# Last routed layer: the low parts of the down weights move from VectorE to GpSimd

## The chip, the cores and the metric

One core of a Trainium2 chip runs the whole program in one launch. The metric is the device time of that launch in microseconds (us). Five engines have queues of their own and meet through semaphores: TensorE (PE in the rows, its weight loads PEld), VectorE (DVE), ScalarE (ACT), GpSimd (POOL) and SyncE (SP), which here issues nearly all DMAs.

## The reference

The model is a small perceiver of two layers: cross attention, a mixing block and a routed feed-forward layer, and then the same kinds again in other forms. The change lies in the last part, a routed feed-forward layer over x of 2 x 128 tokens and 256 features. It has 32 experts of width 176 and a shared one of width 352:

```python
    scores = jax.nn.sigmoid(xf @ w_router)
    # 4 of 8 groups, then 6 of 32 experts by scores + corr_bias
    combine = jnp.zeros((T, E)).at[jnp.arange(T)[:, None], topk_idx].add(topk_w)
    g = jnp.einsum('th,ehm->etm', xf, gate_w)
    u = jnp.einsum('th,ehm->etm', xf, up_w)
    eo = jnp.einsum('etm,emh->eth', jax.nn.silu(g) * u, down_w)
    routed = jnp.einsum('te,eth->th', combine, eo)
    shared = jax.nn.silu(xf @ sh_gate_w) * (xf @ sh_up_w) @ sh_down_w
```

All experts are computed for all tokens; the combine weight is zero where an expert is not chosen.

## The kernel before, in words

**Products in three parts.** The large products run on TensorE in a rounded format, so each operand is split into a high part (the value rounded, names that end in H) and a low part (value minus high part, names that end in L). A product is H·H + H·L + L·H, three matmuls (`product3`, L1753 to L1755 in the trace). High parts of weights are copies made by ScalarE; low parts are subtractions, `tensor_tensor` with the weights and the high part as inputs, both in SBUF.

**The steps of the last layer.** There are 17 steps: step 0 is the shared expert (width 384 after padding), each of steps 1 to 16 takes two experts (2 x 176 = 352 columns). Four steps make a turn in which 8 x 176 hidden columns are cut into 11 blocks of 128: the first step of a turn takes 2 blocks through the down projection, the other three take 3 (`BLOCKS`). In step s TensorE does, in this order: gate and up of step s+1 for token half 0; the transposes of the hidden h of step s (L1893); gate and up of step s+1 for half 1; the down products of step s, which wait for the low part of the down weights (`dnL_ready`) and for the low part of the transposed h (`hTL_ready`).

**Who feeds it.** In step s ScalarE does the silu of gate s+1, half 0 (L839), the copies hTH of the transposed h (L844), the silu of half 1, the high part guH of the gate and up weights of step s+3 (L793), and the high part dnH of the down weights of step s+2 (L848), which waits until the down products of step s are done, since two buffers alternate. VectorE does the hidden product h of step s+1, half 0 (L1348, two instructions), then the low parts hTL (L1358, one for each half), then h of half 1, and then dnL of step s+2 (`split_down`, L1293). GpSimd only forms guL (L546), one instruction of 128x1408 each step.

**Ahead of the steps.** After attention the row statistics are formed; GpSimd raises the variances to the power -1/2 (L436, rstd), VectorE normalises x into xn (L1170), TensorE turns it and does the router product, VectorE copies and splits the turned x (L1093, L1178, L1180) and, before the change, forms dnL of steps 0 and 1, then runs the chain of small routing operations (L1305 to L1336) that ends in `comb`, then h of step 0 (L1343). TensorE meanwhile does gate and up of step 0, and needs h of half 0 before it goes on with step 1, whose output takes the same PSUM buffers.

**Queues.** Order on each engine is the order of the code. SyncE loads, for each step of the loop, first the gate and up weights of four steps later once `guL_ready` says that the old ones are used (L407), then the down weights once `dnL_ready` says so (L418). The loops are hardware loops of four steps.

Of the kernel before, what the change touches and what calls it, by code (L numbers as in the profile page):

```python
# [6 lines left out]
F32 = mybir.dt.float32  # L7
# [4 lines left out]
P = 128  # L12
# [13 lines left out]
E1, M1 = 32, 176  # L26
CH = 2
CW = CH * M1
IT = 8
NCH = IT // CH  # L30
BLOCKS = [(0, 2), (2, 5), (5, 8), (8, 11)]
SHW = 384
# [66 lines left out]
def perceiver(nc, a, out):  # L99
# [4 lines left out]
    def at(name, shape, offset, dtype=F32):  # L104
        n = 4
        for s in shape[1:]:
            n *= s
        assert base + offset + n <= nc.sbuf_usable_end, name
        return nc.alloc_sbuf_tensor_at(name, shape, dtype, offset=base + offset)
# [9 lines left out]
    def sem(name):  # L119
        return ctx.enter_context(nc.semaphore(name))  # L120
# [12 lines left out]
    with ctx:  # L133
# [53 lines left out]
            for n, w, offset in (("w0H", 2 * D, 0), ("w0L", 2 * D, 4), ("d0H", D, 8), ("d0L", D, 10)))  # L187
# [15 lines left out]
        dn1 = at("dn1", [P, NB, D], AT_S1 + 22 * KB)  # L203
        gush = at("gush", [P, KD, 2 * SHW], AT_S1 + 33 * KB)
        dnsh = at("dnsh", [P, SHW // P, D], AT_S1 + 39 * KB)
# [5 lines left out]
        dnH, dnL = ([at(f"{n}{i}", [P, SHW // P, D], AT_MASK + (2 * i + j) * 3 * KB, F32R) for i in range(2)]  # L211
                    for j, n in enumerate(("dnH", "dnL")))
# [8 lines left out]
        def late(name, *shape):  # L221
# [121 lines left out]
        guH_ready, guL_ready, dnH_ready, dnL_ready, xH_ready, xL_ready = (  # L343
            sem(n) for n in ("guH_ready", "guL_ready", "dnH_ready", "dnL_ready", "xH_ready", "xL_ready"))
# [81 lines left out]
        def _(pool):  # L426
# [8 lines left out]
            def rsqrt(dst, src, n):  # L435
                return nc.gpsimd.tensor_tensor(dst, src, halfneg[:, 0:n], ALU.pow)  # L436
# [106 lines left out]
            def gate_up_low(step, par, src, width):  # L543

                pool.wait_ge(guH_ready, step + 1)
                nc.gpsimd.tensor_tensor(guL[par][:, :, 0:width], src[:], guH[par][:, :, 0:width].bitcast(F32),  # L546
                                        ALU.subtract).then_inc(guL_ready, 1)

            gate_up_low(0, 0, gush, 2 * SHW)
            gate_up_low(1, 1, gu1[0], 2 * CW)  # L550
            pool.wait_ge(var_ready, 8)
            rsqrt(rstd[:, 0:B], var[:, 0:B], B).then_inc(rstd_ready, 1)
            for c in range(1, NCH):
                gate_up_low(c + 1, (c + 1) % 2, gu1[c], 2 * CW)
            with pool.Fori(1, E1 // IT) as i:
                for c in range(NCH):
                    gate_up_low(NCH * i + c + 1, (c + 1) % 2, gu1[c], 2 * CW)


        @block.scalar  # L560
# [331 lines left out]
        def _(dve):  # L892
# [30 lines left out]
            c = dve_step(nc.vector.tensor_scalar(sig[:, 1:2], sig[:, 0:1], 1.0, None, ALU.add))  # L923
            d = dve_step(nc.vector.tensor_tensor(qkn[:], cols[:, 0:1], cols[:, 1:2], ALU.mult))
            dve.wait_ge(dve_step.sem, c)
            c = dve_step(nc.vector.reciprocal(sig[:, 2:3], sig[:, 1:2]))
# [144 lines left out]
            n = NG - 1  # L1071
            for j in range(NT // 2 + 1, NT):
                dve.wait_ge(exp_done, n * NT + j + 1)
                c = dve_step(nc.vector.tensor_tensor(M[:], S[:, j - 1, :] if j == NT // 2 + 1 else M[:], S[:, j, :], ALU.add))
# [33 lines left out]
            for b in range(B):  # L1108
                c = dve_step(nc.vector.tensor_scalar(xn[:, b, :], x[:, b, :], mv[:, b, 0:1], rstd[:, b:b + 1],
                                                     ALU.subtract, ALU.mult))  # L1110
# [8 lines left out]
            c = dve_step(nc.vector.tensor_scalar(lin[:, 0, :, 0], cols[:, 2:4], sig[:, 3:4], None, ALU.mult))  # L1119
# [21 lines left out]
            for b in range(B):  # L1141
                dve.wait_ge(dve_step.sem, d - 1 + b)
                c = dve_step(nc.vector.reciprocal(yden[:, b, :], yden[:, b, :]))
# [23 lines left out]
            def normalise_x(n, nx):  # L1167
                norm_stats(x, n)
                for b in range(B):
                    last = nc.vector.tensor_scalar(xn[:, b, :], x[:, b, :], mv[:, b, 0:1], rstd[:, b:b + 1],  # L1170
                                                   ALU.subtract, ALU.mult)
                last.then_inc(xn_ready, 1)
                copy_turned(nx)

            def split_tokens(high, low, n):

                flat = lambda t: t[:].rearrange("p k n -> p (k n)")
                nc.vector.tensor_copy(flat(high), ps[2][:]).then_inc(xH_ready, 1)  # L1178
                dve.wait_ge(xH_ready, n)
                nc.vector.tensor_tensor(flat(low), ps[2][:], flat(high).bitcast(F32), ALU.subtract).then_inc(xL_ready, 1)  # L1180
# [52 lines left out]
            for b in range(B):  # L1233
                c = dve_step(nc.vector.scalar_tensor_tensor(out=yt[:, b, :], in0=x[:, b, :], scalar=rstd[:, b:b + 1],
                                                            in1=summ[:, b, :], op0=ALU.mult, op1=ALU.add))
            dve.wait_ge(dve_step.sem, c)
            row_stats_eps(yt)
            for b in range(B):
                c = dve_step(nc.vector.scalar_tensor_tensor(out=hx[:, b, :], in0=yt[:, b, :], scalar=mv[:, b, 0:1],
                                                            in1=rows[:, 1, :], op0=ALU.subtract, op1=ALU.mult))  # L1240
            dve.wait_ge(dve_step.sem, c)
            dve.wait_ge(rstd_ready, 6)
            for b in range(B):
                c = dve_step(nc.vector.scalar_tensor_tensor(out=x[:, b, :], in0=hx[:, b, :], scalar=rstd[:, b:b + 1],
                                                            in1=xn[:, b, :], op0=ALU.mult, op1=ALU.add))
# [41 lines left out]
            add_to_x(7)  # L1287


            def down_low(step, par, src, n):  # L1290

                dve.wait_ge(dnH_ready, step + 1)
                nc.vector.tensor_tensor(dnL[par][:, 0:n], src, dnH[par][:, 0:n].bitcast(F32),  # L1293
                                        ALU.subtract).then_inc(dnL_ready, 1)

            def split_down(step, c):
                lo, hi = BLOCKS[c]
                down_low(step, (c + 1) % 2, dn1[:, lo:hi], hi - lo)

            normalise_x(8, 6)  # L1300
            split_tokens(xH, xL, 2)
            down_low(0, 0, dnsh[:], SHW // P)
            split_down(1, 0)
            dve.wait_ge(exp1_done, 1)
            then(nc.vector.tensor_scalar(sc1[:, 0], sc1[:, 0], 1.0, None, ALU.add))  # L1305
            then(nc.vector.reciprocal(sc1[:, 1], sc1[:, 0]))
# [12 lines left out]
            for b in range(B):  # L1319
                then(nc.vector.max(top1[:, b, :], gsc1[:, b, :]))  # L1320
                then(nc.vector.memset(top1[:, b, 4:8], -BIG))
                c = dve_step(nc.vector.match_replace(gre1[:, b, :], top1[:, b, :], gsc1[:, b, :], -BIG))
# [7 lines left out]
            for b in range(B):  # L1330
                then(nc.vector.max(top1[:, 2 + b, :], msk1[:, 0, b, :]))
                then(nc.vector.memset(top1[:, 2 + b, 6:8], -BIG))
                c = dve_step(nc.vector.match_replace(msk1[:, 1, b, :], top1[:, 2 + b, :], msk1[:, 0, b, :], -BIG))
# [4 lines left out]
            def products6(step, e, batches=range(B)):  # L1338

                for b in batches:  # L1340
                    dve.wait_ge(silu6_done, B * step + b + 1)
                    if e is None:
                        last = nc.vector.tensor_tensor(h6[:, b, IT * M1 - SHW:IT * M1], ps[2 * b + 1][:, 0:SHW],  # L1343
                                                       sg6[:, b, :], ALU.mult)
                    else:
                        chunk, first = e
                        for j in range(CH):
                            last = nc.vector.scalar_tensor_tensor(  # L1348
                                out=h6[:, b, chunk * CW + j * M1:chunk * CW + (j + 1) * M1],
                                in0=ps[2 * b + 1][:, j * M1:(j + 1) * M1], scalar=comb[:, b, column(first + j)],  # L1350
                                in1=sg6[:, b, j * M1:(j + 1) * M1], op0=ALU.mult, op1=ALU.mult)
                    last.then_inc(h6_ready, 1)

            def turned6(step, n):

                for b in range(B):
                    dve.wait_ge(hTH_ready, B * step + b + 1)
                    nc.vector.tensor_tensor(hTL[:, b, 0:n, :].rearrange("p k t -> p (k t)"), ps[4 + b][:, 0:n * P],  # L1358
                                            hTH[:, b, 0:n, :].rearrange("p k t -> p (k t)").bitcast(F32),
                                            ALU.subtract).then_inc(hTL_ready, 1)  # L1360

            def step6(step, n, e, dn_next=None):

                if e:
                    products6(step + 1, e, range(1))
                turned6(step, n)
                if e:
                    products6(step + 1, e, range(1, B))
                if dn_next is not None:
                    split_down(step + 2, dn_next)  # L1370

            products6(0, None)
            dve.wait_ge(comb_ready, 1)
            step6(0, SHW // P, (0, 0), 1)
            with dve.Fori(0, E1 // IT - 1) as i:
                for c in range(NCH):
                    step6(NCH * i + c + 1, BLOCKS[c][1] - BLOCKS[c][0], ((c + 1) % NCH, IT * i + CH * (c + 1)),
                          (c + 2) % NCH)
            for c in range(NCH):
                step6(E1 // CH - NCH + c + 1, BLOCKS[c][1] - BLOCKS[c][0],  # L1380
                      (c + 1, E1 - IT + CH * (c + 1)) if c < NCH - 1 else None, c + 2 if c + 2 < NCH else None)
            add_to_x(9)


# [615 lines left out]
```

## Time and profile before

| | |
|---|---|
| Time, median of 3 runs | 705.76 us (704.71 to 707.58) |
| The profiled execution, its own time | 706.24 us |
| Its span, first to last instruction | 704.4 us |
| Mean granted TensorE clock | 0.985 |
| TensorE busy, share of span | 644.5 us, 91% |
| VectorE | 489.9 us, 70% |
| ScalarE | 320.5 us, 46% |
| GpSimd | 351.6 us, 50% |

1.84 us of the profiled execution lie outside its span. The steps of the last layer fill about the last 125 us of the span, from 580 to 704 us. Busy shares are means over stages with different limits; what the change is worth is read from that last stage.

### The profile page before, as it was taken

The page shows a single profiled execution, that of the slowest core. Times are in us where ns is not written, and L with a number is a line of the kernel's source. Part 1 is how long each engine was busy: PE and PEld are TensorE (multiplying, and loading weights), DVE is VectorE, ACT ScalarE, POOL GpSimd, SP SyncE. Part 2 cuts the span into 40 slices and gives each one's busy share as a digit, 9 for nine tenths or more (in the row PEclk, how much of TensorE's full clock was granted, in tenths as well). Part 3 has the DMA queues.
Part 4 walks back from the last instruction along what each step waited for, and adds up shares of the span by engine and source line. Part 5 has one row for each costly group of instructions (what it writes and reads, how often), then busy time and mean ns, then how long its engine had stood idle before and what let it go on. Part 6 is the DMA issues. An engine that isn't in the chain of part 4 may idle for free.

```text
span 704.4 us, 9464 instructions
## 1 busy us (share of the span) xinstructions
PE 644.5 (91%) x3206; PEld 486.7 (69%) x3206; DVE 489.9 (70%) x851; ACT 320.5 (46%) x731; POOL 351.6 (50%) x244
## 2 busy tenths in 40 slices
PE   7898998999979999999999589899779989999997
PEld 5556556667666676767666368778646668989997
DVE  4577888788867878878788341566576746675764
ACT  2455834818246280734705041255125634555552
POOL 3557797897758686675855030152100303445450
PEclk9999999999999999999999899999999999999999
DMA  9700000001000041000300450700700101545400
GB/s 315 252 1 1 0 1 1 1 0 31 1 0 2 1 177 62 1 0 1 135 1 1 182 221 0 299 1 0 287 27 0 42 1 57 173 141 179 149 0 16
DMA packets 12377, 48.62 MB, mean 69 GB/s; under 512 B 1840, under 2 KB 2224, under 8 KB 11184
## 3 DMA queue, kind: packets, MB, share of 16 engines
q1 hardware_dynamic: 11632, 46.79, 18.0%
q10 hardware_dynamic: 704, 1.32, 0.6%
q8 instruction: 22, 0.36, 0.2%
q14 instruction: 19, 0.16, 0.1%
HBM read 47.84 MB, written 0.26 MB: 68 GB/s over the span
## 4 chain that ended last, share of the span: by engine, by line
PE 66%; DVE 12%; POOL 8%; ACT 6%; issue 5%; DMA 1%; DVEq 0%; SPq 0%; POOLq 0%; ACTq 0%
PE ps L1526 12%; PE ps L1753 6%; PE ps L1755 5%; PE ps L1754 5%; POOL psums L474 5%; PE ps L1689 4%; PE ps L1514 3%; PE ps L1515 3%; PE ps L1513 3%; PE ps L1736 2%; PE ps L1567 2%; PE ps L1434 2%; PE ps L1496 2%; PE ps L1650 2%; PE ps L1467 1%
## 5 line engine op out<-in xcount | busy, mean ns | idle before, releaser
L474 POOL TENSOR_TENSOR psums<-psums,S 128x512 f32<-128x512 f32 x104 | 135.4, 1302 | 13.9
L1526 PE MATMUL ps<-S,V 128*128 128x512 f32 x256 | 128.3, 592 | 0.0
L975 DVE SCALAR_TENSOR_TENSOR S<-ps,krstd,maskT 128x512 f32<-128x512 f32 x128 | 95.8, 750 | 44.4 <-PE ps L1515 36.0
L1513 PE MATMUL ps<-QH,KH 128*128 128x512 f32 x128 | 92.4, 722 | 0.8 <-DVE S L975 0.8
L1001 DVE TENSOR_TENSOR S<-S,ps 128x512 f32<-128x512 f32 x128 | 78.9, 681 | 7.5 <-PE ps L1539 7.5
L546 POOL TENSOR_TENSOR guL<-gu,guH 128x1408 fp32r<-128x1408 f32 x16 | 51.5, 3219 | 64.3 <-ACT guH L793 64.3
L643 ACT ACTIVATE S<-S 128x512 f32<-128x512 f32 x128 | 72.9, 638 | 1.1 <-DVE S L1001 1.1
L965 DVE TENSOR_TENSOR ps<-ps,S 128x512 f32<-128x512 f32 x104 | 71.6, 689 | 0.0
L458 POOL TENSOR_TENSOR KL<-K,KH 128x512 fp32r<-128x512 f32 x32 | 44.6, 1401 | 42.5 <-ACT K L580 28.9
L1526 PEld LDWEIGHTS ps<-S,V 128*128 128x128 f32 x256 | 46.7, 189 | 15.3 <-issue 6.5
L1293 DVE TENSOR_TENSOR dnL<-dn,dnH 128x768 fp32r<-128x768 f32 (+1 forms) x16 | 37.0, 2310 | 29.1 <-ACT dnH L848 29.1
L436 POOL TENSOR_TENSOR rstd<-var,halfneg 128x2 f32<-128x2 f32 (+1 forms) x8 | 6.7, 843 | 92.3 <-DVE var L904 62.4
L1514 PE MATMUL ps<-QL,KH 128*128 128x512 f32 x128 | 50.8, 397 | 0.0
L1515 PE MATMUL ps<-QH,KL 128*128 128x512 f32 x128 | 50.6, 396 | 0.0
L614 ACT ACTIVATE QH<-QF 128x512 fp32r<-128x512 f32 x8 | 5.0, 630 | 95.0 <-PE ps L1515 95.0
L1753 PE MATMUL ps<-guH,xH 128*128 128x352 f32 (+1 forms) x136 | 46.1, 339 | 1.8 <-DVE h L1343 1.6
L1754 PE MATMUL ps<-guL,xH 128*128 128x352 f32 (+1 forms) x136 | 44.6, 328 | 0.0
L1755 PE MATMUL ps<-guH,xL 128*128 128x352 f32 (+1 forms) x136 | 44.6, 328 | 0.0
L1513 PEld LDWEIGHTS ps<-QH,KH 128*128 128x128 f32 x128 | 24.4, 191 | 25.4 <-issue 23.2
L1514 PEld LDWEIGHTS ps<-QL,KH 128*128 128x128 f32 x128 | 24.5, 191 | 23.5 <-issue 23.3
L436 POOL TENSOR_TENSOR krstd<-kvar,halfneg 128x8 f32<-128x8 f32 x16 | 28.5, 1781 | 21.7 <-DVE kvar L958 21.7
L577 ACT ACTIVATE K<-ps,wkvF 128x512 f32<-128x512 f32 x32 | 22.0, 687 | 36.9 <-PE ps L1496 15.3
(260 smaller groups left out, 1615.5 us busy)
## 6 DMA issues: line engine op xcount, KB each, us to landing
gu<-in_gu SPq DMA_DIRECT2D x16, 704.0 KB, 4.4
w<-in_w SPq DMA_DIRECT2D x1, 4608.0 KB, 13.6
dn<-in_down SPq DMA_DIRECT2D x12, 384.0 KB, 3.2
ctxF<-in_ctxT SPq DMA_DIRECT2D x8, 512.0 KB, 12.3
wo<-in_wo SPq DMA_DIRECT2D x2, 2048.0 KB, 13.5
d<-in_d SPq DMA_DIRECT2D x1, 2304.0 KB, 18.7
wsw<-in_wsw SPq DMA_DIRECT2D x1, 2048.0 KB, 7.4
wq<-in_wq SPq DMA_DIRECT2D x1, 2048.0 KB, 10.7
```

Source lines behind the costliest of these rows:

```text
L474: nc.gpsimd.tensor_tensor(psums[n % 2][:], S[:, 0, :] if j == 1 else psums[n % 2][:], S[:, j, :], ALU.add).then_inc(psum_step, 1)
L643: nc.scalar.activation(S[:, j, :], S[:, j, :], ACT.Exp).then_inc(exp_done, 1)
L965: nc.vector.tensor_tensor(M[:] if j == NT - 1 else MB[:], S[:, 0, :] if j == 1 else MB[:], S[:, j, :], ALU.max).then_inc(max_step, 1)
L975: nc.vector.scalar_tensor_tensor(out=S[:, j, :].rearrange("p (h q) -> p h q", h=GH), in0=SC[j % 3][:].rearrange("p (h q) -> p h q", h=GH), ...
L1001: nc.vector.tensor_tensor(S[:, j, :], S[:, j, :], MB[:], ALU.subtract).then_inc(sub_done, 1)
L1513: mm(SC[j % 3][:], KH[:, keys], QH[:], start=True, stop=False)
L1514: mm(SC[j % 3][:], KH[:, keys], QL[:], start=False, stop=False)
L1515: mm(SC[j % 3][:], KL[:, keys], QH[:], start=False, stop=True).then_inc(s_done, 1)
L1526: last = mm(PO[:], V[n // 2 % 2][:, j, n % 2, :], S[:, j, :], start=(j == 0), stop=(j == NT - 1))
L1753: mm(dst, lH, rH, start=(start and k == 0), stop=False, skip_group_check=True)
L1754: mm(dst, lH, rL, start=False, stop=False, skip_group_check=True)
L1755: last = mm(dst, lL, rH, start=False, stop=(stop and k == len(pairs) - 1), skip_group_check=True)
```

## The change

GpSimd forms all 17 low parts of the down weights, and VectorE none. On GpSimd each stands behind the gate and up part of the following step: rstd, dnL 0, guL 2, dnL 1, guL 3, dnL 2, and so on to guL 16, dnL 15, dnL 16. Nothing else is edited; the semaphores are the same, so SyncE's and TensorE's waits on `dnL_ready` now look at GpSimd.

```diff
@@ gpsimd
+            def down_low(step, par, src, n):
+
+                pool.wait_ge(dnH_ready, step + 1)
+                nc.gpsimd.tensor_tensor(dnL[par][:, 0:n], src, dnH[par][:, 0:n].bitcast(F32),
+                                        ALU.subtract).then_inc(dnL_ready, 1)
+
+            def down_block(step, c):
+                lo, hi = BLOCKS[c]
+                down_low(step, (c + 1) % 2, dn1[:, lo:hi], hi - lo)
+
             gate_up_low(0, 0, gush, 2 * SHW)
             gate_up_low(1, 1, gu1[0], 2 * CW)
             pool.wait_ge(var_ready, 8)
             rsqrt(rstd[:, 0:B], var[:, 0:B], B).then_inc(rstd_ready, 1)
+            down_low(0, 0, dnsh[:], SHW // P)
             for c in range(1, NCH):
                 gate_up_low(c + 1, (c + 1) % 2, gu1[c], 2 * CW)
+                down_block(c, c - 1)
             with pool.Fori(1, E1 // IT) as i:
                 for c in range(NCH):
                     gate_up_low(NCH * i + c + 1, (c + 1) % 2, gu1[c], 2 * CW)
+                    down_block(NCH * i + c, (c + NCH - 1) % NCH)
+            down_block(E1 // CH, NCH - 1)
@@ vector
-            def down_low(step, par, src, n):
-
-                dve.wait_ge(dnH_ready, step + 1)
-                nc.vector.tensor_tensor(dnL[par][:, 0:n], src, dnH[par][:, 0:n].bitcast(F32),
-                                        ALU.subtract).then_inc(dnL_ready, 1)
...
             normalise_x(8, 6)
             split_tokens(xH, xL, 2)
-            down_low(0, 0, dnsh[:], SHW // P)
-            split_down(1, 0)
             dve.wait_ge(exp1_done, 1)
...
-            def step6(step, n, e, dn_next=None):
+            def step6(step, n, e):
 
                 if e:
                     products6(step + 1, e, range(1))
                 turned6(step, n)
                 if e:
                     products6(step + 1, e, range(1, B))
-                if dn_next is not None:
-                    split_down(step + 2, dn_next)
```

GpSimd's queue ahead of its loop, before: behind the third group of rstd stand the two low parts that are made during attention, the last rstd, and the gate and up parts of steps 2 to 4.

```order
L436 TENSOR_TENSOR rstd<-var,halfneg 128x2 x3
L546 TENSOR_TENSOR guL_128<-gush,guH_126 128x1536
L546 TENSOR_TENSOR guL_129<-gu_117,guH_127 128x2x704
L436 TENSOR_TENSOR rstd<-var,halfneg 128x2
L546 TENSOR_TENSOR guL_128<-gu_118,guH_126 128x2x704
L546 TENSOR_TENSOR guL_129<-gu_119,guH_127 128x2x704
L546 TENSOR_TENSOR guL_128<-gu_120,guH_126 128x2x704
```

The same place after the change:

```order
L546 TENSOR_TENSOR guL_129<-gu_117,guH_127 128x2x704
L436 TENSOR_TENSOR rstd<-var,halfneg 128x2
L552 TENSOR_TENSOR dnL_132<-dnsh,dnH_130 128x768
L546 TENSOR_TENSOR guL_128<-gu_118,guH_126 128x2x704
L552 TENSOR_TENSOR dnL_133<-dn_121,dnH_131 128x512
L546 TENSOR_TENSOR guL_129<-gu_119,guH_127 128x2x704
L552 TENSOR_TENSOR dnL_132<-dn_121,dnH_130 128x768
L546 TENSOR_TENSOR guL_128<-gu_120,guH_126 128x2x704
L552 TENSOR_TENSOR dnL_133<-dn_121,dnH_131 128x768
```

dnL of step 0 now stands directly behind the last rstd, for which VectorE's xn waits; the other three come one behind each guL.

VectorE's queue where the steps begin, before (the splits of x, then dnL of steps 0 and 1, then the first of the routing operations):

```order
L1093 COPY xnT<-ps 128x512
L1178 CAST xH<-ps 128x512
L1180 TENSOR_TENSOR xL<-ps,xH 128x512
L1293 TENSOR_TENSOR dnL_132<-dnsh,dnH_130 128x768
L1293 TENSOR_TENSOR dnL_133<-dn_121,dnH_131 128x512
L1305 TENSOR_SCALAR sc_140<-sc_140 128x64
```

and after the change:

```order
L1107 COPY xnT<-ps 128x512
L1192 CAST xH<-ps 128x512
L1194 TENSOR_TENSOR xL<-ps,xH 128x512
L1307 TENSOR_SCALAR sc_140<-sc_140 128x64
L1308 RECIPROCAL sc_140<-sc_140 128x64
```

The routing operations follow the split directly.

VectorE's last steps, before (steps 13 to 15, behind the loop):

```order
L1348 SCALAR_TENSOR_TENSOR h_124<-ps,comb,sg_125 128x176 x2
L1358 TENSOR_TENSOR hTL<-ps,hTH 128x256 x2
L1348 SCALAR_TENSOR_TENSOR h_124<-ps,comb,sg_125 128x176 x2
L1293 TENSOR_TENSOR dnL_133<-dn_121,dnH_131 128x768
L1348 SCALAR_TENSOR_TENSOR h_124<-ps,comb,sg_125 128x176 x2
L1358 TENSOR_TENSOR hTL<-ps,hTH 128x384 x2
L1348 SCALAR_TENSOR_TENSOR h_124<-ps,comb,sg_125 128x176 x2
L1293 TENSOR_TENSOR dnL_132<-dn_121,dnH_130 128x768
```

and after the change:

```order
L1350 SCALAR_TENSOR_TENSOR h_124<-ps,comb,sg_125 128x176 x2
L1360 TENSOR_TENSOR hTL<-ps,hTH 128x256 x2
L1350 SCALAR_TENSOR_TENSOR h_124<-ps,comb,sg_125 128x176 x4
L1360 TENSOR_TENSOR hTL<-ps,hTH 128x384 x2
```

The dnL that stood between h of half 1 and the next step's h of half 0 is gone, so h and hTL of a step wait for nothing on VectorE but their own inputs.

## Rows read from the trace of the kernel before

**Rows 1.** Line L1753 after 545 us: TensorE idle until hTL (us, times).

```profile
  DVE hTL L1358: 4.9, 9
```

**Rows 2.** TensorE's timeline, steps 1, 14, 15: start us, us, engine, line.

```profile
599.68 0.36 PE L1753 MATMUL ps<-dnH,hTH 128*128 128x256 f32 x1 [0.54 <-DVE hTL L1358]
...
687.64 0.32 PE L1755 MATMUL ps<-guH,xL 128*128 128x352 f32 x1
688.80 0.36 PE L1753 MATMUL ps<-dnH,hTH 128*128 128x256 f32 x1 [0.84 <-DVE hTL L1358]
...
691.02 0.33 PE L1753 MATMUL ps<-guH,xH 128*128 128x352 f32 x1
...
695.36 0.32 PE L1755 MATMUL ps<-guH,xL 128*128 128x352 f32 x1
695.52 0.28 PE L1753 MATMUL ps<-dnH,hTH 128*128 128x256 f32 x1
```

**Rows 3.** Timelines of POOL, DVE and ACT in the same steps.

```profile
683.53 3.23 POOL L546 TENSOR_TENSOR guL<-gu,guH 128x1408 fp32r<-128x1408 f32 x1 [3.63 <-ACT guH L793]
...
684.45 3.13 DVE L1293 TENSOR_TENSOR dnL<-dn,dnH 128x768 fp32r<-128x768 f32 x1 [1.52 <-ACT dnH L848]
687.50 0.70 DVE L1348 SCALAR_TENSOR_TENSOR h<-ps,comb,sg 128x176 f32<-128x176 f32 x2
688.12 1.00 DVE L1358 TENSOR_TENSOR hTL<-ps,hTH 128x384 fp32r<-128x384 f32 x2
...
692.16 0.96 DVE L1293 TENSOR_TENSOR dnL<-dn,dnH 128x768 fp32r<-128x768 f32 x1 [2.42 <-ACT dnH L848]
...
694.27 1.01 DVE L1358 TENSOR_TENSOR hTL<-ps,hTH 128x384 fp32r<-128x384 f32 x2
...
685.42 0.46 ACT L839 ACTIVATE sg<-ps 128x352 f32<-128x352 f32 x1 [1.01 <-PE ps L1755]
```

**Rows 4.** GpSimd's low parts elsewhere, by line: ns min/median/max.

```profile
L482 POOL TENSOR_TENSOR ctxL<-ctxF,ctxH x8: 2352/2372/2395, 57.5 to 192.8; 128x1024 fp32r<-128x1024 f32 x8
...
L458 POOL TENSOR_TENSOR KL<-K,KH x32: 1262/1288/4988, 12.2 to 334.4; 128x512 fp32r<-128x512 f32 x32
```

**Rows 5.** Timelines: POOL and DVE in step 0, ACT, SP's queue.

```profile
588.29 3.22 POOL L546 TENSOR_TENSOR guL<-gu,guH 128x1408 fp32r<-128x1408 f32 x1 [11.46 <-ACT guH L793]
...
590.75 0.71 DVE L1348 SCALAR_TENSOR_TENSOR h<-ps,comb,sg 128x176 f32<-128x176 f32 x2 [2.45 <-ACT sg L839]
...
691.28 0.85 ACT L848 ACTIVATE dnH<-dn 128x768 fp32r<-128x768 f32 x1 [2.82 <-PE ps L1755]
...
666.53 0.33 SPq L418 DMA_DIRECT2D dn<-in_down  x1
```

**Rows 6.** Timelines of POOL, DVE, PE ahead of step 0.

```profile
576.13 0.70 POOL L436 TENSOR_TENSOR rstd<-var,halfneg 128x2 f32<-128x2 f32 x1 [18.32 <-DVE var L904]
...
576.87 0.73 DVE L1170 TENSOR_SCALAR xn<-xres,mv,rstd 128x256 f32<-128x256 f32 x2 [0.81 <-POOL rstd L436]
...
580.28 0.95 DVE L1293 TENSOR_TENSOR dnL<-dnsh,dnH 128x768 fp32r<-128x768 f32 x1
581.15 0.68 DVE L1293 TENSOR_TENSOR dnL<-dn,dnH 128x512 fp32r<-128x512 f32 x1
581.75 0.19 DVE L1305 TENSOR_SCALAR sc<-sc 128x64 f32<-128x64 f32 x1
...
587.98 0.40 PE L1753 MATMUL ps<-guH,xH 128*128 128x352 f32 x1 [1.57 <-DVE h L1343]
```

**Rows 7.** Timelines of POOL and DVE in the cross attention.

```profile
57.47 2.35 POOL L482 TENSOR_TENSOR ctxL<-ctxF,ctxH 128x1024 fp32r<-128x1024 f32 x1
...
58.51 1.35 DVE L945 TENSOR_SCALAR qvar<-qss 128x4 f32<-128x4 f32 x1
```

**Rows 8.** 1 us stretches: length, PE busy (x), clock, DMA share, GB/s.

```profile
581.00:582.00 1.00, 1.00 (x4) 0.50 0.00 0
...
400.00:401.00 1.00, 0.00 (x0) 0.50 0.94 406
```

More of the change, by code:

```diff
@@ L1287, in _ @@
             add_to_x(7)
-            def down_low(step, par, src, n):
-                dve.wait_ge(dnH_ready, step + 1)
-                nc.vector.tensor_tensor(dnL[par][:, 0:n], src, dnH[par][:, 0:n].bitcast(F32),
-                                        ALU.subtract).then_inc(dnL_ready, 1)
-            def split_down(step, c):
-                lo, hi = BLOCKS[c]
-                down_low(step, (c + 1) % 2, dn1[:, lo:hi], hi - lo)
             normalise_x(8, 6)
             split_tokens(xH, xL, 2)
-            down_low(0, 0, dnsh[:], SHW // P)
-            split_down(1, 0)
             dve.wait_ge(exp1_done, 1)
@@ L1368, in step6 @@
                     products6(step + 1, e, range(1, B))
-                if dn_next is not None:
-                    split_down(step + 2, dn_next)
             products6(0, None)
             dve.wait_ge(comb_ready, 1)
-            step6(0, SHW // P, (0, 0), 1)
+            step6(0, SHW // P, (0, 0))
             with dve.Fori(0, E1 // IT - 1) as i:
                 for c in range(NCH):
-                    step6(NCH * i + c + 1, BLOCKS[c][1] - BLOCKS[c][0], ((c + 1) % NCH, IT * i + CH * (c + 1)),
-                          (c + 2) % NCH)
+                    step6(NCH * i + c + 1, BLOCKS[c][1] - BLOCKS[c][0], ((c + 1) % NCH, IT * i + CH * (c + 1)))
             for c in range(NCH):
                 step6(E1 // CH - NCH + c + 1, BLOCKS[c][1] - BLOCKS[c][0],
-                      (c + 1, E1 - IT + CH * (c + 1)) if c < NCH - 1 else None, c + 2 if c + 2 < NCH else None)
+                      (c + 1, E1 - IT + CH * (c + 1)) if c < NCH - 1 else None)
             add_to_x(9)
```

## The prediction

> **What bounds the kernel now.** I read the page's busy shares first, then the chain that ended last, then for the last stage the timeline of each engine, and the waits of TensorE's lines. TensorE is busy 91% of the span, and in the steps of the last layer it is nearly always at work, so only its stalls there can be won. For the down products' first matmul the view by line says what they are: 4.9 us of idle in 9 cases, all until VectorE's hTL [rows 1]. The last of the nine, 0.94 us, belongs to step 16, which has no gate and up left to cover the transposes; the others are the change's to win.
>
> The timeline shows how long such a stall really is. In step 14 the last gate matmul starts at 687.64 and the first down matmul at 688.80, 1.16 us later; in step 15 the same pair stands at 695.36 and 695.52, 0.16 apart [rows 2]. So the stall costs 1.00 us, not the 0.84 that the row gives as idle, and the restarted matmul takes 0.36 instead of 0.28 us: 0.08 more. Why step 14 stalls is seen on the other engines [rows 3]: GpSimd's guL runs from 683.53 to 686.76. VectorE's dnL starts inside it at 684.45 and ends at 687.58, 3.13 us for what takes 0.96 when GpSimd is idle (692.16). Behind it stand h (687.50) and hTL (688.12), although their silu was done at 685.88. Nothing but dnL held them. A subtraction of two SBUF tensors on VectorE thus makes no headway until GpSimd's has ended (687.58 is 0.82 after 686.76, less than its own 0.96).
>
> **The change, part by part.**
>
> *Steps 1 to 14: 15 dnL leave VectorE.* I measured the distance between last gate matmul and first down matmul in every step and took 0.16 off. Eleven steps have more: 0.70 (the stall that begins before 599.68 [rows 2]), 0.57, 0.30, 0.32, 0.96, 0.34, 0.29, 0.99, 0.35, 0.28 and 1.00, together 6.10 us. Eleven restarts of 0.08 add 0.9. Together 7.0 us. What is late next: without dnL, h starts when the silu ends. In step 15 that path, with dnL over early, ends with both hTL at 695.28 [rows 3], and the first half's hTL is ready by 694.8; TensorE asks for it at 695.52 [rows 2]. That is 0.7 us of slack in a step of three blocks, and a step of two blocks has shorter transposes and hTL. So I take all 7.0 back and no new stall. h and hTL read one operand from PSUM, and h of 590.75 took 0.71 us while guL ran from 588.29 to 591.51 [rows 5], the same as 0.70 without it, so a busier GpSimd doesn't stretch them.
>
> *The same dnL on GpSimd.* GpSimd's subtractions of two SBUF tensors take 1.29 us for 512 columns and 2.37 for 1024 [rows 4], 3.22 for 1408; between the first two, 768 columns come to 1.8 us and 512 to 1.3. GpSimd's load is then 3.2 + 1.8 = 5.0 us in a step of about 6.4 (TensorE's matmuls of four steps last 25.7). Its idle ahead of a guL was 3.63 us before [rows 3], so 1.8 fit. dnH is done before guL ends (dnL could start at 684.45, guL ended at 686.76), so GpSimd doesn't wait between the two; dnL of a step is then ready at about 688.6 instead of 687.58, one us later, and it is needed a whole step later, at 695.52. guL itself stays where it is: the one that ended at 686.76 was read first at 691.02 [rows 2, 3], 4.3 us of slack. Cost nothing. If the cover went, each us of lateness beyond 4.3 would come through once a step.
>
> *Queues passed.* SyncE's load of down weights waits for dnL, and the load of the next gate and up weights stands behind it. Both come about 1 us later in the loop. The last of them was issued at 666.53 and its copy by ScalarE came at 691.28 [rows 5], 25 us later. The first waits for dnL of step 1, which moves from 581.8 to behind guL 2, about 592.8; its data is used in step 5, more than 20 us later. Nothing. The address registers that GpSimd's loop now computes are hidden in its idle time.
>
> *Ahead of the steps.* VectorE's two dnL, from 580.28 to the routing operations at 581.75, go: 1.47 us off a chain whose end, h of step 0, TensorE awaits for 1.57 us before 587.98 [rows 6]. If nothing else moved, this stall would shrink by 1.47. But dnL 0 now stands right behind rstd on GpSimd, and its dnH was made before the statistics. So it starts at about 576.85, together with VectorE's xn (576.87), and lasts to 578.65. Is xn held by it? At 58.51 a `tensor_scalar` of VectorE with one SBUF input and 4 columns took 1.35 us and ended at 59.86, when GpSimd's subtraction ended at 59.82 [rows 7]; its usual time is 0.17. xn is a `tensor_scalar` from SBUF to SBUF too. I take it that xn, or at least its second half, gets through only when dnL 0 is over: its end moves from 577.60 to about 579.2 (578.65 + 0.73, less 0.14 of start that lies under the wait as with dnL above). All of TensorE's and VectorE's work up to step 1 hangs on xn: +1.6. Less 1.47, this part comes to +0.1. The two ends: -1.5 if xn isn't held, +0.1 if it is; the second is nearer to the row of 58.51.
>
> By the Trainium skill ("SBUF — State Buffer", Who interferes with whom) VectorE and GpSimd share a port pair, which `tensor_scalar` takes in its two-port modes and a two-input SBUF operation takes against a GpSimd operation that reads SBUF; the second to issue blocks fully. The rows of dnL and of 58.51 agree, and for xn the rule speaks for the +0.1 rather than the -1.5.
>
> **The sum.** 706.24 (profiled execution) - 7.0 + 0.1 = 699.3 us. The median of the runs is 0.5 below the profiled one, so against it the same sum gives 698.8; I say 699.2.
>
> **The rivals.**
> 1. *xn is not held.* For it: xn has pointer scalars and 256 columns, and no row shows such an operation beside a GpSimd one. Then both parts gain: 706.24 - 7.0 - 1.5 = 697.7.
> 2. *The longer idle costs clock.* TensorE had half the granted clock (1.2 of 2.4 GHz) at 581 us, after the idle behind attention, as it had at 400 us behind a longer idle [rows 8]. With xn held, the idle at 580 grows by 1.6 us, and the half clock may last longer. Gate and up of step 0 would run at half throughout: 24 matmuls, 0.32 apart instead of the 0.17 of full clock, are 7.7 us from 582.1 on, ending at 589.8 instead of about 588: +1.7, so 701.0. Against it: only a part of the idle is new, and router and gate matmuls fill the rest.
> 3. *The stalls stay in part,* because something that I take as early (silu, hTH) is late once TensorE is faster. If half remains: 706.24 - 3.5 + 0.1 = 702.8, no change that can be told. Against it: steps 15 and four others have no stall with VectorE's path as it is.
> 4. *Slower: GpSimd becomes the bound.* Its order is fixed, so a slow dnL delays every guL. A GpSimd subtraction of 512 columns once took 4.99 us where 1.29 is usual [rows 4], beside a long VectorE operation. If dnL took 5.0 in each step, the load would be 8.2 against 6.4: 1.8 us in each of some 14 steps, 25 us, near 724. It decides from about 3.7 us a dnL, twice my estimate (3.2 of load to fill, and 7.0 / 14 = 0.5 more to eat the gain). Against it: VectorE has no two-SBUF operation left in the steps.
>
> **How the numbers follow.** The forecast (xn held, all stalls gone) 0.50; rival 1 0.28; rival 2 0.09; rival 3 0.06; rival 4 0.03; others 0.04. The likeliest gives 699.2. Around each case the runs scatter by about 1 us (704.71 to 707.58 before). The range takes in rivals 1 and 2 with this scatter and ends short of 702.8: 696.7 to 702.2. About 0.5%, 3.5 us or 702.2, is what a measurement of this kernel can tell from no change: faster 0.91, within 0.06, slower 0.03.
>
> **What would show it.** dnL on GpSimd near 1.8 us and 1.3 us; first down matmul 0.16 us behind the last gate matmul in all of steps 1 to 15, and of TensorE's waits for hTL only step 16's 0.9 left; guL followed by dnL without a gap, then idle of about 1.5 us; xn ending near 579.2 (or at 577.6: rival 1) and dnL 0 from 576.85. The prediction is wrong if dnL on GpSimd takes over 3 us, if TensorE waits for guL or dnL anywhere, or if hTL is still late with nothing ahead of it.

## The result

The changed kernel took 703.81 us (median of 20 runs, 696.82 to 708.64); the kernel before, run beside it on the same chips, 709.29 us (20 runs, 703.84 to 713.87). The ratio is 0.9922, with a 95% interval of 0.9895 to 0.9948: 5.5 us or 0.8% faster. Here and below the medians are of all runs, while the ratios leave out slow ones, runs more than 1.5% above the fastest of their kernel (two of the 20 of the changed kernel). I had forecast 699.2 us (696.7 to 702.2). The sign and the mechanism were right; the time fell above the range, and the gain was 5.5 us where the sum had 6.9.

The profiled execution of the changed kernel took 706.47 us, more than the 706.24 of the one before. The traces show why that comparison misleads. From the page of the changed kernel, engines and granted clock:

```profile
span 704.7 us, 9455 instructions
PE 649.3 (92%) x3206; PEld 491.5 (70%) x3206; DVE 455.7 (65%) x834; ACT 320.1 (45%) x731; POOL 380.0 (54%) x261
...
PEclk9999999999999999999999889999999998999999
```

VectorE lost 34 us of busy time, GpSimd gained 28. The rstd that starts the last layer ran at 576.13 us before [rows 6]; in this execution it starts at 582.37, though nothing ahead of it is changed. Summed over 1 us stretches, TensorE had spent 17.1 us at half clock (1.2 of 2.4 GHz) up to there in the trace before, and 30.7 us in this one. So I compare from rstd on. To the last down matmul's start it is 125.41 us before (701.54 - 576.13) and 119.42 after (701.79 - 582.37): 5.99 us less, which agrees with the 5.5 of the runs.

**The steps.** From the first gate matmul of step 1 to the last down matmul it is 113.56 us before and 106.54 after: 7.02 us less. Who waited for whom after the change, from 590 us on (us in total, times, longest):

```profile
DVE h L1350 <- ACT sg L853: 64.4, 32, 3.5
...
POOL guL L546 <- ACT guH L807: 32.3, 15, 12.2
...
POOL dnL L552 <- ACT dnH L862: 2.2, 1, 2.2
...
PE ps L1752 <- DVE hTL L1360: 0.9, 1, 0.9
```

TensorE's nine waits for hTL [rows 1] are down to one, that of step 16. VectorE now waits for the silu, and from step 1 on TensorE waits for VectorE in step 16 alone. In all of steps 0 to 15 the first down matmul starts 0.15 to 0.16 us behind the last gate and up matmul. Part of GpSimd's timeline, one instruction to a row:

```profile
672.13 3.21 POOL L546 TENSOR_TENSOR guL<-gu,guH 128x1408 fp32r<-128x1408 f32 x1 [1.62 <-ACT guH L807]
675.30 1.30 POOL L552 TENSOR_TENSOR dnL<-dn,dnH 128x512 fp32r<-128x512 f32 x1
678.77 3.22 POOL L546 TENSOR_TENSOR guL<-gu,guH 128x1408 fp32r<-128x1408 f32 x1 [2.18 <-ACT guH L807]
681.95 1.85 POOL L552 TENSOR_TENSOR dnL<-dn,dnH 128x768 fp32r<-128x768 f32 x1
685.22 3.22 POOL L546 TENSOR_TENSOR guL<-gu,guH 128x1408 fp32r<-128x1408 f32 x1 [1.41 <-ACT guH L807]
```

dnL follows guL without a gap, in 1.30 and 1.85 us, and once the steps run evenly the idle time behind it is 0.9 to 2.2 us, where GpSimd's idle time ahead of a guL was 3.63 [rows 3].

**Ahead of the steps.** GpSimd's and VectorE's timelines after the change:

```profile
582.37 0.69 POOL L436 TENSOR_TENSOR rstd<-var,halfneg 128x2 f32<-128x2 f32 x1 [18.32 <-DVE var L918]
583.03 1.80 POOL L552 TENSOR_TENSOR dnL<-dnsh,dnH 128x768 fp32r<-128x768 f32 x1
...
583.10 2.20 DVE L1184 TENSOR_SCALAR xn<-xres,mv,rstd 128x256 f32<-128x256 f32 x2 [0.81 <-POOL rstd L436]
...
589.01 0.20 DVE L1307 TENSOR_SCALAR sc<-sc 128x64 f32<-128x64 f32 x1 [0.94 <-ACT sc L890]
```

xn took 0.73 us [rows 6] and now takes 2.20, until 0.47 us after GpSimd's dnL 0 has ended. The view by line splits it:

```profile
L1184 DVE TENSOR_SCALAR xn<-xres,mv,rstd x2: 401/1141/1881, 583.1 to 584.9; 128x256 f32<-128x256 f32 x2
```

The first instruction takes 1.88 us, the second 0.40. Step 1's first gate matmul then starts 12.88 us after rstd (595.25), against 11.85 before (587.98). So this part lost 1.03 us, not 0.1. TensorE's timeline and the granted clock show the rest of it: the router's eight matmuls, and 1 us stretches (length, PE busy, clock, DMA share, GB/s).

```profile
586.80 1.92 PE L1688 MATMUL ps<-router,xnT 128*128 128x32 f32 x8 [0.79 <-DVE xnT L1107]
```

```profile
586.00:587.00 1.00, 0.21 (x2) 0.81 0.00 0
587.00:588.00 1.00, 1.00 (x6) 0.50 0.00 0
...
592.00:593.00 1.00, 1.00 (x5) 0.50 0.00 0
593.00:594.00 1.00, 1.00 (x7) 0.78 0.00 0
```

The clock is low from 586.6 to 593.4, 6.8 us; before it was low for 3.4 us, and the router had been done by then. Here the router runs at half clock, and VectorE waits 0.94 us for the exponential of its result before the routing operations can start. What step 1 waits for is the end of that chain, h of step 0, but by little. VectorE's h and TensorE's last matmul of step 0's gate and up and first of step 1, after the change:

```profile
594.55 0.55 DVE L1345 TENSOR_TENSOR h<-ps,sg 128x384 f32<-128x384 f32 x1
...
594.85 0.34 PE L1754 MATMUL ps<-guH,xL 128*128 128x384 f32 x1
595.25 0.40 PE L1752 MATMUL ps<-guH,xH 128*128 128x352 f32 x1
```

h ends at 595.10, and step 1 starts 0.15 us later. TensorE had done gate and up of step 0 partly at half clock: its last matmul starts 0.40 us ahead of step 1, where 0.17 is the usual distance, so only about 0.2 us were left there.

### The profile page after: what moved, and what is told of

The parts are those of the page before. It is cut to its first block, busy times and chain, and to the rows that moved or that the text cites. A ratio compares the mean times of both kernels' runs of the same rounds, so it can differ in the third digit from the quotient of the medians.

```text
span 704.7 us, 9455 instructions
## 1 busy us (share of the span) xinstructions
PE 649.3 (92%) x3206; PEld 491.5 (70%) x3206; DVE 455.7 (65%) x834; ACT 320.1 (45%) x731; POOL 380.0 (54%) x261
## 4 chain that ended last, share of the span: by engine, by line
PE 71%; DVE 10%; POOL 8%; ACT 5%; issue 4%; DMA 1%; SPq 0%; DVEq 0%; POOLq 0%; ACTq 0%
PE ps L1525 12%; PE ps L1752 7%; PE ps L1754 6%; PE ps L1753 6%; POOL psums L474 5%; PE ps L1688 5%; PE ps L1513 3%; PE ps L1512 3%; PE ps L1514 3%; PE ps L1735 2%; PE ps L1566 2%; PE ps L1495 2%; PE ps L1433 2%; PE ps L1649 2%; PE ps L1466 1%
## 5 line engine op out<-in xcount | busy, mean ns | idle before, releaser
L1350 DVE SCALAR_TENSOR_TENSOR h<-ps,comb,sg 128x176 f32<-128x176 f32 x64 | 22.7, 397 | 64.4 <-ACT sg L853 64.4
L1753 PE MATMUL ps<-guL,xH 128*128 128x352 f32 (+1 forms) x136 | 44.8, 329 | 0.0
```

Source lines behind the costliest of these rows:

```text
L1753: mm(dst, lH, rL, start=False, stop=False, skip_group_check=True)
```

## The experiments

The times are medians of the runs, and each ratio is to the kernel before, run beside it on the same chip. The medians of different rows can't be compared with each other: beside the experiments the kernel before had a median of 710.14 us on one chip (for rows 3 to 6 of the table) and of 706.36 us on another (for the last four). "Ahead" is the time from rstd to the first gate matmul of step 1, "steps" the time from there to the last down matmul's start, "low" the half-clock time within both, all from the one profiled execution of each kernel.

| kernel | ratio (95%) | median us | ahead | steps | low |
|---|---|---|---|---|---|
| before | 1 | 709.29 | 11.85 | 113.56 | 3.4 |
| changed | 0.9922 (0.9895 to 0.9948) | 703.81 | 12.88 | 106.54 | 6.8 |
| dnL 0 ahead of rstd | 0.9842 (0.9783 to 0.9901) | 698.06 | 10.62 | 106.58 | 3.4 |
| first two on VectorE | 0.9899 (0.9855 to 0.9942) | 702.06 | 11.84 | 106.58 | 3.4 |
| only the first two moved | 1.0024 (0.9987 to 1.0061) | 711.82 | 12.88 | 113.56 | 6.8 |
| all on VectorE, other place | 0.9885 (0.9831 to 0.9940) | 700.61 | 11.85 | 106.56 | 3.4 |
| longer hold | 0.9914 (0.9873 to 0.9955) | 699.94 | 12.05 | 106.58 | 0 |
| dnL 0 in pieces (1 run) | | 701.04 | 10.96 | 106.58 | 3.4 |
| dnL twice (1 run) | | 699.56 | 12.89 | 106.59 | 6.8 |
| dnL 0 ahead and hold | 0.9899 (0.9853 to 0.9944) | 700.85 | 10.64 | 108.16 | 3.4 |

**dnL 0 ahead of rstd.**

```diff
+            down_low(0, 0, dnsh[:], SHW // P)
             pool.wait_ge(var_ready, 8)
             rsqrt(rstd[:, 0:B], var[:, 0:B], B).then_inc(rstd_ready, 1)
-            down_low(0, 0, dnsh[:], SHW // P)
```

> The changed kernel, with dnL of step 0 ahead of the last rstd on GpSimd instead of right behind it. Theory (the shared SBUF port): GpSimd does it in its idle time behind attention, xn's two instructions are back to 0.73 us, and the stretch from the start of rstd to gate and up of step 1 shrinks from 12.9 us in the changed kernel (11.85 before) to about 10.3, since VectorE's 1.47 us of dnL stay gone: 2.5 us better than the changed kernel where the clock is low as long as there, 1.5 where it is not; about 8.5 us, 1.2%, faster than before. Rival (xn was late for another reason, such as a late rstd): xn stays at 2.2 us and the time is that of the changed kernel, 5.5 to 6 us faster than before.

GpSimd's and VectorE's timelines of this kernel:

```profile
573.51 1.82 POOL L552 TENSOR_TENSOR dnL<-dnsh,dnH 128x768 fp32r<-128x768 f32 x1 [15.27 <-ACT dnH L862]
576.56 0.70 POOL L436 TENSOR_TENSOR rstd<-var,halfneg 128x2 f32<-128x2 f32 x1 [1.23 <-DVE var L918]
...
577.29 0.73 DVE L1184 TENSOR_SCALAR xn<-xres,mv,rstd 128x256 f32<-128x256 f32 x2 [0.81 <-POOL rstd L436]
```

Step 1 starts 10.62 us after rstd, 2.26 earlier than in the changed kernel, near the 2.5 expected. xn is not held once no GpSimd subtraction runs beside it. By its trace (10.62 + 106.58 us) this is the fastest kernel of the study. Its ratio, 0.984, is the lowest too, but its interval overlaps those of the other kernels that gain, the changed kernel's barely. TensorE still waits 0.51 us for h of step 0 here, where it waited 1.57 before [rows 6].

**First two on VectorE.** The changed kernel, with the old lines for steps 0 and 1 (VectorE's two helpers of before come back with them):

```diff
-            down_low(0, 0, dnsh[:], SHW // P)
...
-                down_block(c, c - 1)
+                if c > 1:
+                    down_block(c, c - 1)
@@ vector
             split_tokens(xH, xL, 2)
+            down_low(0, 0, dnsh[:], SHW // P)
+            split_down(1, 0)
```

> The changed kernel, with dnL of steps 0 and 1 back on VectorE, ahead of the routing; the other 15 stay on GpSimd. Theory: the steps keep the whole gain (from gate and up of step 1 to the last down matmul 106.5 us, 113.6 before), and the part ahead is that of before, 11.85 us from rstd: 7.0 us faster than before, 1 us better than the changed kernel. Rival (the part ahead pays too, as 1.47 us less on VectorE's chain): 1.5 us slower than the changed kernel, 4.5 us faster than before.

The steps keep the whole gain and the part ahead is that of before. By the trace it is 1.0 us better than the changed kernel; the two intervals of the ratio overlap, so the runs alone don't tell them apart.

**Only the first two moved.** The kernel before, with `down_low(0, ...)` behind rstd and `down_block(1, 0)` behind guL 2 on GpSimd, without VectorE's dnL of steps 0 and 1, and in VectorE's `down_low`:

```diff
+                dve.wait_ge(dnL_ready, step)
                 dve.wait_ge(dnH_ready, step + 1)
```

> The kernel before, with only dnL of steps 0 and 1 on GpSimd (step 0 right behind rstd, step 1 behind the gate and up part of step 2). The first dnL left on VectorE also waits for the second, so that the count stays in order. Theory: xn's two instructions take 2.2 us again, the part ahead takes 0.1 to 1.0 us more than before, by how long the clock is low; the steps are those of before, 113.6 us: same time or 1 us slower. Rival (less work on VectorE's chain is a gain): 1.5 us faster.

xn takes 2.2 us again, the part ahead 12.88, the steps 113.56, to 0.01 us those of the changed kernel and of before. The two halves of the change are thus told apart and add up: +1.03 and -7.02. The ratio, 1.0024 (0.9987 to 1.0061), agrees with +1.03 us (1.0015) and excludes the rival's gain of 1.5 (0.998).

**All on VectorE, in another place.**

```diff
                 turned6(step, n)
+                if dn_next is not None:
+                    split_down(step + 1, dn_next)
                 if e:
                     products6(step + 1, e, range(1, B))
-                if dn_next is not None:
-                    split_down(step + 2, dn_next)
...
```

The calls of `step6`, which name the blocks, are shifted by one step to match.

> The kernel before, all dnL on VectorE, but dnL of step s+2 is formed a step later, between hTL and h of half 1 of step s+1, where GpSimd is idle. Theory: what held hTL was that VectorE waits for GpSimd's guL with dnL in hand; dnL then takes 0.96 us, there is no stall ahead of the down matmuls, and the steps take 106.5 us as in the changed kernel; the part ahead is that of before: 7.0 us faster than before, 1 us better than the changed kernel. Rival (VectorE has too much to do, and the gain needs the work off it): dnL again takes 2 to 3 us or delays h of half 1, TensorE waits for h ahead of the transposes, and less than half of the 7.0 us is gained.

VectorE's and GpSimd's timelines of this kernel around one dnL:

```profile
627.50 0.74 DVE L1358 TENSOR_TENSOR hTL<-ps,hTH 128x256 fp32r<-128x256 f32 x2
628.16 0.95 DVE L1293 TENSOR_TENSOR dnL<-dn,dnH 128x768 fp32r<-128x768 f32 x1
629.21 0.71 DVE L1348 SCALAR_TENSOR_TENSOR h<-ps,comb,sg 128x176 f32<-128x176 f32 x2
...
623.97 3.21 POOL L546 TENSOR_TENSOR guL<-gu,guH 128x1408 fp32r<-128x1408 f32 x1 [3.43 <-ACT guH L793]
630.41 3.22 POOL L546 TENSOR_TENSOR guL<-gu,guH 128x1408 fp32r<-128x1408 f32 x1 [3.22 <-ACT guH L793]
```

dnL stands between two guL and takes 0.95 us; no dnL in the kernel takes more (0.68 to 0.95 in all 16 of the steps). The steps take 106.56 us. So the 7 us were never VectorE's load: they were the time in which VectorE stood with dnL in hand until GpSimd's guL was over. Seen from the last gate and up matmul of a step, dnL starts about 3 us later than it did before. Moving the work to the other engine and moving it 3 us along the same queue are worth the same in the steps.

**Longer hold.** `PAUSES[5]` from 12 to 18 filler calls ahead of the turn of xn, in the changed kernel.

> The changed kernel with 18 instead of 12 filler matmul calls on TensorE ahead of the turn of xn (1.4 us more work in a stretch where it would idle, nothing waits for them longer than for xn). Theory (the clock adds to xn's delay): TensorE's idle before the turn is as short as in the kernel before, so the clock is low for about 3.4 us at the most behind it, not 6.9; the router matmuls (1.92 us in the changed kernel, 1.06 before) are at full clock, the routing starts 0.9 us earlier, and gate and up of step 1 starts 12.0 us after rstd instead of 12.9; about 0.9 us better than the changed kernel. Rival (xn's delay alone makes the 1.0 us): still 12.9.

Step 1 starts 12.05 us after rstd, as expected. The router takes 1.08 us, and the clock stays at 1.00 from rstd to the end:

```profile
580.15 0.66 PE L1681 MATMUL ps<-consts,xn 128*128 128x128 f32 x4 [0.79 <-DVE xn L1184]
581.59 1.08 PE L1688 MATMUL ps<-router,xnT 128*128 128x32 f32 x8 [0.79 <-DVE xnT L1107]
...
589.20 0.40 PE L1752 MATMUL ps<-guH,xH 128*128 128x352 f32 x1 [1.83 <-DVE h L1345]
```

This splits the +1.03: 0.20 remain with the clock at full (12.05 - 11.85), near the +0.1 of the sum, and 0.83 are the half clock under the router. The first routing operation starts 5.81 us after rstd here, 6.64 in the changed kernel and 5.62 before, and from there to step 1 it is 6.23 to 6.25 us in all ten kernels, so the whole difference is made ahead of the routing. The 0.20 are about +1.47 for xn and -1.28 for the two dnL: VectorE no longer has them in hand, but the routing now stands 0.04 us behind the exponential of the router's result. The gain is seen in the trace alone; the ratio, 0.9914, doesn't tell this kernel from the changed one.

**dnL 0 in pieces.**

```diff
-            down_low(0, 0, dnsh[:], SHW // P)
+            pool.wait_ge(dnH_ready, 1)
+            nc.gpsimd.tensor_tensor(dnL[0][:, 0:1], dnsh[:, 0:1], dnH[0][:, 0:1].bitcast(F32), ALU.subtract)
+            pool.wait_ge(xn_ready, 6)
+            nc.gpsimd.tensor_tensor(dnL[0][:, 1:3], dnsh[:, 1:3], dnH[0][:, 1:3].bitcast(F32),
+                                    ALU.subtract).then_inc(dnL_ready, 1)
```

> The changed kernel with dnL of step 0 in two pieces: one of three blocks (128x256) right behind rstd, the other two once xn is done. Theory (xn waits for exactly the GpSimd subtraction that is ahead of it): the first piece takes 0.7 us instead of 1.8, so xn's first instruction takes 0.8 instead of 1.88 us and the two together 1.1 instead of 2.2. Rival (a fixed delay behind rstd): still 2.2.

The first piece takes 0.72 us, xn's first instruction 0.81, as this view by line shows (longest of the two), where the whole dnL 0 of 1.80 us made it 1.88:

```profile
L1188 DVE TENSOR_SCALAR xn<-xres,mv,rstd x2: 401/604/806, 579.6 to 580.3; 128x256 f32<-128x256 f32 x2
```

In these two traces xn's delay follows the length of the GpSimd instruction that it starts behind; with none there, as in the first experiment, it is gone.

**dnL twice.** In GpSimd's `down_low`, for steps 1 to 16 (`scratch` is a buffer that nobody reads, `dnsh0` the source of step 0):

```diff
+                if src is not dnsh0:
+                    nc.gpsimd.tensor_tensor(scratch[par][:, 0:n], src, dnH[par][:, 0:n].bitcast(F32), ALU.subtract)
```

> The changed kernel, in which GpSimd does each subtraction of steps 1 to 16 twice, the first time into a buffer that nobody reads: 3.6 us of dnL a step, the 3.7 at which the prediction put the point where the gain is lost. Theory: GpSimd's load is 6.9 us against 6.4 a step, it falls behind by 0.5 us a step, which first eats guL's slack of 3 to 4 us; TensorE waits for guL in the last steps alone, and the steps take 106.5 to 110 us. Rival (the prediction's sum without the slack): 0.5 us in each of 14 steps, 113.5 us, the time of before.

GpSimd now works without idle time, guL directly behind the second dnL. Its timeline, and TensorE's first reading of the last guL:

```profile
661.68 3.27 POOL L548 TENSOR_TENSOR guL<-gu,guH 128x1408 fp32r<-128x1408 f32 x1
664.88 1.87 POOL L557 TENSOR_TENSOR scratch<-dn,dnH 128x768 fp32r<-128x768 f32 x1
666.67 1.88 POOL L558 TENSOR_TENSOR dnL<-dn,dnH 128x768 fp32r<-128x768 f32 x1
668.46 3.28 POOL L548 TENSOR_TENSOR guL<-gu,guH 128x1408 fp32r<-128x1408 f32 x1
...
680.95 3.27 POOL L548 TENSOR_TENSOR guL<-gu,guH 128x1408 fp32r<-128x1408 f32 x1
...
684.53 0.32 PE L1759 MATMUL ps<-guL,xH 128*128 128x352 f32 x1
```

Yet the steps take 106.59 us, as before the doubling. A period of four steps takes GpSimd 26.1 us (642.38 to 668.46) and TensorE about 25.7, so it falls behind by 0.1 us a step, not 0.5: one step in four has two blocks only, and this the expectation had left out. But it does fall behind: a guL was ready 1.76 us before TensorE read it at the start of the loop and only 0.31 us at its end (684.22 to 684.53), against 2.8 to 3.8 us in the changed kernel once its steps run evenly. So twice the present dnL is already slightly too much for GpSimd, and the loop ends about three steps before TensorE would have to wait.

**dnL 0 ahead and hold.** The first experiment's kernel, with 14 filler calls ahead of the turn and 5 behind it.

> The first experiment's kernel (dnL of step 0 ahead of rstd) with 14 instead of 12 filler calls ahead of the turn of xn and 5 behind it, while VectorE copies the turned x: TensorE idles less than 1 us at a time there. Theory: the clock doesn't fall in the last 130 us, gate and up of step 0 takes 4.1 us instead of 5.6; but step 1 waits for h, behind the chain of routing operations on VectorE, so it starts only 0.1 to 0.2 us earlier than the 10.6 us after rstd: at most 0.3 us better than that kernel. Rival (gate and up of step 0 is what ends last there): 1.2 us better.

The first half came true: gate and up of step 0 ran at full clock, and step 1 still started 10.64 us after rstd, so the chain of routing operations on VectorE is what ends last there. The second half didn't. TensorE, done earlier, waited longer, and the clock fell behind that wait instead:

```profile
586.88 0.40 PE L1753 MATMUL ps<-guH,xH 128*128 128x352 f32 x1 [1.91 <-DVE h L1345]
```

```profile
587.00:588.00 1.00, 1.00 (x6) 0.83 0.00 0
588.00:589.00 1.00, 1.00 (x6) 0.50 0.00 0
```

The steps took 108.16 us, 1.6 more than in the first experiment's kernel, so by the trace this kernel is worse than that one and not up to 0.3 us better. The same 3.4 us of half clock, which cost step 1 nothing there, now lay where all of TensorE's work is on the path. That the longer wait made the clock fall isn't shown: with the longer hold TensorE waited 1.83 us at the same place, and the clock stayed full.

## Why the prediction was right, and where it was wrong

**The stalls of the steps: right.** The term of 7.0 us, read as distance from last gate matmul to first down matmul plus slower restarts, measured 7.02: in the traces 6.10 of it are distance and 0.92 the rest. The idle column alone would have said 4.0 (4.9 less step 16's). That nothing else is late next held too.

**dnL on GpSimd, and the queues: right.** 1.84 us and 1.30 us against 1.8 and 1.3; SyncE's later loads and the fixed order cost nothing. The rival in which GpSimd becomes the bound put its point at 3.7 us a dnL, with every step taken for one of three blocks and guL's slack left out. With 3.6 us in a step of three blocks nothing was lost in 16 steps, though almost all of that slack was used up.

**xn is held: right, and sized right** (1.47 us for 1.6). Rival 1, xn free, is excluded. The Trainium skill ("SBUF — State Buffer", Who interferes with whom) says that a `tensor_scalar` in a two-port mode and GpSimd block each other for a whole instruction, by order of issue; the traces agree, with 1.88 and 0.81 us behind subtractions of 1.80 and 0.72, the GpSimd one having started 0.07 us earlier. Whether xn runs in such a mode no row shows.

**The term of +0.1 for the part ahead: mis-sized; it measured +1.03.** With the clock at full it would have been +0.20; the step that failed is that the sum put the cost of the clock at nothing. It was my rival 2, which I gave a chance of 0.09 and priced through gate and up of step 0. The longer low clock came in all three profiles with the whole dnL 0 behind rstd and the hold unchanged (6.8 us low, 3.4 before and in those with xn free), and it acted through the router, whose half-speed matmuls delay the routing chain by 0.83 us. Gate and up of step 0 was late too, and came within 0.2 us of being what step 1 waits for.

**The base: wrong, and this is what put the time outside the range.** I set the sum on one execution of 706.24 us and a median of three runs. Over 20 runs, these three among them, the kernel before had 709.29. The difference, 3.5 us, is larger than the error of the gain, 1.4; with the base of 705.76 the measured gain of 5.5 would have given 700.3, inside the range. The scatter that I took as 1 us is 10 from the fastest run to the slowest, and it goes almost wholly with one quantity, the time that TensorE spends at half clock. Each run lists its mean granted clock; half-clock time is 2 x (1 - clock) x span. Over the 46 runs of the kernel before beside the experiments, time against half-clock time is a line of slope 0.47 with correlation 0.99; it meets zero at 696 us, and 20 us of half clock give 705 while 31 give 710. The profile that I worked from had 20.5 us, where the mean of the 46 is 26.7. Fitted with one slope over all timed kernels, the changed kernel lies 7.4 us below before at equal half-clock time, and the first experiment's 8.2. The 7.4 are not the gain: the changed kernel's own 3.4 us more of half clock ahead of step 1 cost 1.6 of them, which leaves 5.8, near the 5.99 of the traces and the 5.5 of the runs. Why more low stretches come in one run than in another wasn't tested; in the trace after they fall ahead of the change, in code that is the same (at 113, 451, 512 and 533 us in the trace after, none of which is low in that before).

## What to carry to other kernels

When an engine is late with an instruction, look whether another engine's instruction ends just before it does: here 7 us came from a 0.96 us subtraction that VectorE started while GpSimd's guL ran, and moving it 3 us down the same queue was worth as much as moving it off. Work moved onto a helper engine should go where no critical two-input or SBUF-to-SBUF operation of VectorE runs beside it, ahead of the helper's own critical result rather than right behind. Before giving an absolute time, compare the profiled run's clock with those of other runs: a gain can be read from one trace, a base cannot.

## What was not expected of the hardware

The time that TensorE spends at half clock accounts for nearly all the scatter of this kernel: 0.47 us lost per us at 1.2 GHz, between 14 and 37 us of it in a run of the kernel before. An instruction of VectorE that started 0.07 us behind GpSimd's waited for all 1.80 us of it. And filler matmuls ahead of a short wait left the clock at full there but not behind the next wait (1.91 us), where 3.4 us of half clock cost 1.6 us; in another kernel the clock stayed full behind a wait of 1.83 us at the same place, and what decides between the two stays open.
